# Early attention scores in two pairs of PSUM banks, value-maximum transposes behind the first late scores

### Which function is being tuned?

```python
# 8 batches of 64 query rows (D = 512), context ctx_2048: (8, 1601, 512) = 12808 keys
def _L1_xattn_ref(x, cond, Wq, bq, Wkv, bkv, Wp, bp):   # H = 16 heads, hd = 32
    B, N, C = x.shape
    q = (x @ Wq + bq).reshape(1, B * N, H, hd)
    kv = (cond @ Wkv + bkv).reshape(1, -1, 2, H, hd)
    k, v = (kv[:, :, 0], kv[:, :, 1])
    q = jnp.transpose(q * scale, (0, 2, 1, 3)); k, v = ...   # all (1, H, rows, hd)
    q = _fq_sym(q, axis=-1)      # rounded to 127 steps of the largest magnitude
    k = _fq_sym(k, axis=-1)      # along axis
    v = _fq_sym(v, axis=2)       # one scale per channel, over all keys
    attn = jnp.einsum('bhqd,bhkd->bhqk', q, k)
    attn = jax.nn.softmax(attn.astype(jnp.float32), axis=-1)
    attn = _fq_unsigned(attn, axis=-1)
    out = jnp.einsum('bhqk,bhkd->bhqd', attn, v)
    return jnp.transpose(out, (0, 2, 1, 3)).reshape(B, N, C) @ Wp + bp

x = x + _L0_xattn_ref(_layernorm(x), ctx_2048, ctx_2048, ...)
x = x + _L0_attn_ref(_layernorm(x), ...)
x = x + _L0_ffn_ref(_layernorm(x), ...)
x = x + _L1_xattn_ref(_layernorm(x), ctx_2048, ...)      # the change acts here
x = x + _L1_attn_ref(_layernorm(x), ...)
x = x + _L1_ffn_ref(_layernorm(x), ...)
```

### What was edited?

The keys' transposes move from bank 4 to bank 3, and the values' second bank from 3 to 4. The early scores alternate between banks 6 and 7 (even chunks) and banks 4 and 5 (odd chunks); chunk 1 waits for the last value eviction from bank 4, and chunk m from 2 on waits for the eviction of chunk m - 2. The bank pairs are now passed as (partition, bank, column) views. In the cross-attention block the four transposes of the value maxima come after the second late chunk.

```diff
--- before.py
+++ after.py
@@ -227,7 +227,7 @@
 
     def __init__(self, env, ctx):
         self.env = env
-        self.kbank, self.vbank, self.kTbank = env.bank[0:2], env.bank[2:4], env.bank[4]
+        self.kbank, self.vbank, self.kTbank = env.bank[0:2], (env.bank[2], env.bank[4]), env.bank[3]
         GT, LG = self.GT, self.LG
 
         def sb(name, shape, dt=F32):
@@ -1476,7 +1476,7 @@
         self.v_loaded = [sem(f"v_loaded{i}") for i in range(self.V_RING)]
         self.k_loaded = [sem(f"k_loaded{i}") for i in range(self.RING)]
         self.early_full, self.early_out = sem("early_full"), sem("early_out")
-        self.early_banks = env.psum[:, 5 * BANK:7 * BANK]
+        self.early_banks = [env.psum[:, b * BANK:(b + 2) * BANK].rearrange("p (s k) -> p s k", s=2) for b in (6, 4)]
 
     def loads_of(self, r):
 
@@ -1510,18 +1510,18 @@
         i = (p * self.NR + r) % self.RING
         for side in range(2):
             lanes, n = slice(side * 2 * HD, (side + 1) * 2 * HD), self.side_width(c, side)
-            last = self.env.nc.tensor.matmul(dst[:, side * BANK:side * BANK + n], self.env.qT[lanes, p, :], self.keys[lanes, i, at:at + n], start=True, stop=True)
+            last = self.env.nc.tensor.matmul(dst[:, side, 0:n], self.env.qT[lanes, p, :], self.keys[lanes, i, at:at + n], start=True, stop=True)
         return last
 
     def scores_out(self, dst, src, c, top):
 
         if c == self.COLUMNS - 1:
             n = KEYS % self.CW
-            to, of = dst[:, 0:n], src[:, 0:n]
+            to, of = dst[:, 0:n], src.rearrange("p s k -> p (s k)")[:, 0:n]
         else:
             at = self.columns(c)[1]
             to = dst[:, 0:self.RANGE].rearrange("p (s k) -> p s k", s=2)[:, :, at:at + BANK]
-            of = src.rearrange("p (s k) -> p s k", s=2)
+            of = src
         return self.env.nc.vector.tensor_scalar(to, of, 1.0, None, ALU.mult, ALU.max, accum_out=top)
 
     def load_values(self, eng, n):
@@ -1544,14 +1544,16 @@
 
         if m * self.CW % self.RANGE == 0:
             self.keys_ready(pe, m * self.CW // self.RANGE)
-        if m:
-            pe.wait_ge(self.early_out, m)
-        self.score(self.early_banks, 0, m).then_inc(self.early_full, 1)
+        if m == 1:
+            pe.wait_ge(self.kv.v_ready, KT - 1)
+        if m >= 2:
+            pe.wait_ge(self.early_out, m - 1)
+        self.score(self.early_banks[m % 2], 0, m).then_inc(self.early_full, 1)
 
     def early_scores_out(self, dve, m):
         dve.wait_ge(self.early_full, m + 1)
         r = m * self.CW // self.RANGE
-        self.scores_out(self.first_scores[:, r * self.RANGE:(r + 1) * self.RANGE], self.early_banks, m, self.env.first_max[:, m:m + 1]).then_inc(self.early_out, 1)
+        self.scores_out(self.first_scores[:, r * self.RANGE:(r + 1) * self.RANGE], self.early_banks[m % 2], m, self.env.first_max[:, m:m + 1]).then_inc(self.early_out, 1)
 
 
 def cross_attention(env, loads, delta_weights):
@@ -1642,7 +1644,7 @@
             bias_ready, t_full, t_dve, t_act, pv_done, o_done = (sem(n) for n in ("bias_ready", "t_full", "t_dve", "t_act", "pv_done", "o_done"))
             b_step, o_step = sem("b_step"), sem("o_step")
 
-            s_ps = [env.psum[:, i * CW:(i + 1) * CW] for i in range(2)]
+            s_ps = [env.psum[:, i * CW:(i + 1) * CW].rearrange("p (s k) -> p s k", s=2) for i in range(2)]
             TB = env.bank[4:6]
 
             def by_dve(k):
@@ -1742,12 +1744,13 @@
                             last = nc.tensor.matmul(o_ps(p), pT[j % PB][0:n, m, :], v_, start=t == 0, stop=t == KT - 1)
                         last.then_inc(pv_done, 1)
 
-                    for j in range(ND):
-                        last = nc.tensor.transpose(env.bank[7][:, j * P:(j + 1) * P], env.vmax[:, j * P:(j + 1) * P], env.ident[:])
-                    last.then_inc(vmaxT_full, 1)
                     for k in range(-1, STEPS + LP):
                         for g in to_score(k):
                             score(g)
+                            if g == EARLY_CH + 1:
+                                for j in range(ND):
+                                    last = nc.tensor.transpose(env.bank[7][:, j * P:(j + 1) * P], env.vmax[:, j * P:(j + 1) * P], env.ident[:])
+                                last.then_inc(vmaxT_full, 1)
                             if g == SCALE_AT + 2:
                                 pe.wait_ge(built, 1)
                                 pe.wait_ge(diag_ready, 1)
```

### What does the profiler show before the change?

The page is one execution under the profiler, slowest core; times in us unless marked ns, Lnnn a source line. Parts: engine busy times, 40 slices in busy tenths (PEclk is TensorE's granted clock), DMA queues, the critical chain, the costliest instruction groups (busy, mean ns, idle before and its releaser), DMA issues. The chain is left out here.

```text
span 1337.9 us, 17949 instructions; the slowest of 8 cores (1327.8 to 1337.9 us)
## 1 busy us (share of the span) xinstructions
PE 1212.6 (91%) x6691; PEld 786.2 (59%) x6691; DVE 907.5 (68%) x1719; ACT 404.3 (30%) x621; POOL 396.3 (30%) x356
## 2 busy tenths in 40 slices
PE   6899999999989997999799999979999967977657
PEld 5576576675676785757576666724555552356522
DVE  6567577576586697547875545859999963688831
ACT  2231121121121131212131112106999963710011
POOL 2332232222222332212222222204666631232100
PEclk9899999999999998999899999969999998987769
DMA  9786786777655436313288883648888768893000
GB/s 263 234 243 190 220 271 208 230 236 233 182 139 194 131 110 223 96 48 103 86 279 277 267 262 92 203 135 300 275 293 284 247 213 302 281 295 125 1 5 4
DMA packets 151398, 260.27 MB, mean 195 GB/s; under 512 B 14664, under 2 KB 75208, under 8 KB 151184
## 3 DMA queue, kind: packets, MB, share of 16 engines
q1 hardware_dynamic: 130864, 207.29, 50.1%
q10 hardware_dynamic: 20448, 51.83, 11.6%
HBM read 206.50 MB, written 52.59 MB: 194 GB/s over the span
## 5 line engine op out<-in xcount | busy, mean ns | idle before, releaser
L347 PE MATMUL banks<-kv_w_hi,kv_ctxT_hi 128*128 128x512 f32 x808 | 342.0, 423 | 29.2 <-POOL kv_ctxT_lo L408 16.1
L347 PE MATMUL banks<-kv_w_hi,kv_ctxT_lo 128*128 128x512 f32 x808 | 323.0, 400 | 0.0
L347 PE MATMUL banks<-kv_w_lo,kv_ctxT_hi 128*128 128x512 f32 x808 | 322.6, 399 | 0.0
L423 POOL TENSOR_TENSOR kv_kn<-kv_kn,kv_ks 128x512 f32<-128x512 f32 (+1 forms) x101 | 106.4, 1053 | 416.1 <-DVE kv_kn L467 416.1
L347 PEld LDWEIGHTS banks<-kv_w_hi,kv_ctxT_hi 128*128 128x128 f32 x808 | 156.0, 193 | 95.3 <-issue 49.6
L408 POOL TENSOR_TENSOR kv_ctxT_lo<-kv_ctxT,kv_ctxT_hi 128x512 fp32r<-128x512 f32 (+1 forms) x101 | 131.6, 1303 | 214.9 <-ACT kv_ctxT_hi L379 214.8
L347 PEld LDWEIGHTS banks<-kv_w_hi,kv_ctxT_lo 128*128 128x128 f32 x808 | 155.9, 193 | 36.0
L347 PEld LDWEIGHTS banks<-kv_w_lo,kv_ctxT_hi 128*128 128x128 f32 x808 | 156.6, 194 | 28.7 <-issue 1.1
L459 DVE TENSOR_TENSOR kv_kn<-banks,kv_bias 128x512 f32<-128x512 f32 (+1 forms) x101 | 69.4, 687 | 133.1 <-PE banks L347 133.0
L401 ACT COPY kv_kT<-banks 128x512 f32<-128x512 f32 (+1 forms) x101 | 59.0, 584 | 250.4 <-PE banks L364 250.2
L1513 PE MATMUL banks<-common,qT 64*128 64x512 f32 (+1 forms) x416 | 122.8, 659 | 8.6 <-DVE common L1525 7.0
(11 more groups left out here) (392 smaller groups left out, 1557.8 us busy)
## 6 DMA issues: line engine op xcount, KB each, us to landing
kv_ctxT<-ctxT SPq DMA_DIRECT2D x50, 512.0 KB, 7.9
v_d<-kv_values SPq DMA_DIRECT2D x25, 1024.0 KB, 5.1
k_d<-kv_kT SPq DMA_DIRECT2D x50, 512.0 KB, 6.2
common<-ctxT SPq DMA_DIRECT2D x24, 1024.0 KB, 10.9
common<-ctx ACTq DMA_DIRECT2D x48, 512.0 KB
common<-k_d SPq DMA_DIRECT2D x44, 512.0 KB, 4.6
common<-v_d ACTq DMA_DIRECT2D x22, 544.0 KB, 5.2
common<-L_ffn_Wg SPq DMA_DIRECT2D x8, 1024.0 KB, 8.0
```

What stands on the lines that cost most here:

```text
L347: last = self.env.nc.tensor.matmul(bank, a[:, c, :], b[:, c, f], start=c == 0 and m == 0, stop=c == ND - 1 and m == 2)
L423: nc.gpsimd.tensor_tensor(heads, heads, repeat(self.ks[j % 2][0:n, 0, :].rearrange("p (h a) -> p h a", a=1), 2, HD), ALU.mult).then_inc(se ...
```

### How long did it take before?

| What | Before |
|---|---|
| measured time, median of 3 runs | 1332.59 us (1332.51 to 1333.21) |
| the profiled execution's own time | 1339.59 us |
| its span, slowest core | 1337.9 us (cores 1327.8 to 1337.9) |
| PE busy | 1212.6 us, 91% |
| VectorE busy | 907.5 us, 68% |
| L1513 score matmuls, all | 122.8 us busy, 8.6 us idle before them |
| L1525 score evictions to ca_scores, 67 | 78.7 us busy, 10.3 us idle before them |

### What was expected?

The prediction took the handover between TensorE and VectorE on one shared bank pair as the bound where the change acts. It summed 1332.6 - 7.4 - 0.8 = 1324.4 us, with a range of 1321.5 to 1329.0 us.

### Did it help?

The kernel now needs 0.76% less time.

The changed kernel takes 1322.24 us (median of 4 runs, 1321.75 to 1324.61) against 1332.55 us for the kernel before, run on the same chip (median of 4, 1330.68 to 1333.21). The ratio is 0.9924 with a 95% interval of 0.9911 to 0.9938: 10.3 us faster, and by the interval 8.3 to 11.9 us. Median times in this document leave out executions in which a pair of cores lagged behind the others and made the time over 10 us longer; the experiments' ratios still include one such execution of the kernel before, and in two of them (one pair again, and the clock held up) one of their own.

The account below looks back on a forecast made before the run.

Parts of the forecast that it names:

- Giving the early score chunks two pairs of PSUM banks in turn: Six early score chunks: alternating bank pairs ends the wait for each eviction and removes 7 to 9 us.
- The prediction's sum: Whole kernel: 1332.6 us less 7.4 us for the early chunks and 0.8 us for the transposes, 1324.4 us.
- the prediction's two cases: Early score chunks with two pairs: the last eviction ends near 889.8 us if the clock falls; VectorE ends near 887.5 us otherwise.
- a falling clock: Early score chunks: four chunks of 2.08 us and key transposes end near 888.5 us, the last eviction near 889.8 us.
- a clock that holds: Early score chunks: VectorE bounds them, six evictions of 1.28 us from 878.3 us and small work ending near 887.5 us.
- Banks 3 and 4 changing owners: Keys and values: bank 4 moves from keys to values and bank 3 the other way, changing no wait.
- Moving the value maxima's transposes behind the first late scores: Cross-attention block: 1.09 us of transposes, put behind two chunks, run while VectorE evicts, giving about 0.8 us.
- Nothing took the gain back: Cross attention: bound by TensorE and VectorE, not by loads, so it starts and ends earlier.
- The feared case: Cross attention: key and value loads come no earlier, the block waits, a later clock rise adds: 1336 us; slower 0.03.

Follow-up runs that it names:

- one pair again: The changed kernel with both early pairs set to banks 6 and 7, every chunk waiting for the eviction before it: 1331.1 us, ratio 1.0017 to the kernel before.
- the clock held up: The kernel before with five bf16 matmuls of 512 columns into bank 7 after each of the first five early chunks: 1332.2 us, ratio 1.0010.

### Why was the prediction right, and where its sizes were off?

**Giving the early score chunks two pairs of PSUM banks in turn was said to remove 7 to 9 us; this holds, and it is the main cause of the 10.3 us.** With one shared pair TensorE, which scores a chunk, and VectorE, which evicts it, took turns, 3.44 us a chunk. From the first early eviction to the end of the sixth the kernel before took 18.1 us in the median core, the changed one 10.0 us, 8.1 us less. With one pair put back and all else kept changed, the kernel took 1331.1 us and the stretch 17.5 us; the changed kernel took 1322.24 us. So the alternation is worth 7.5 to 8.1 us of the stretch. The prediction's sum had used 7.4 us.

**The new stretch is shorter than either of the prediction's two cases.** With a falling clock the prediction let four chunks run in a row at 2.08 us each, ending 11.5 us after the first eviction began. The trace has 10.0 us: chunks 2 and 3 took 2.70 us together and chunks 4 and 5 3.78 us, since the clock fell later. It was 0.68 of full speed on average from 870 to 881 us on the slowest core, where the kernel before had 0.50 from 880 to 897 us. With a clock that holds the prediction had 9.2 us. On two of the eight cores all six chunks ran at full clock and the stretch took 8.5 us. That the 7.4 us of the sum came so near is in part luck, as both of its ends were too long: 18.4 us before, the slowest core's, where the median core took 18.1 us in that profile and 17.5 us in two others with a single pair, and 11.0 us after, where it took 10.0 us. These are the windows of the slowest core and of one of the two with full clock (us, busy PE, PEld, DVE, ACT, POOL, granted clock, DMA share, GB/s):

```profile
870.00:881.00 11.00, 7.61 (x26) 2.69 (x24) 9.34 (x17) 0.77 (x2) 1.04 (x1) 0.68 0.72 201
```

```profile
865.00:874.00 9.00, 4.71 (x20) 1.58 (x20) 8.40 (x15) 0.53 (x2) 0.69 (x1) 1.00 0.88 241
```

The first and the last eviction on the core of the second:

```profile
865.11 1.20 DVE L1525 TENSOR_SCALAR_CACHE_REDUCE common<-banks 128x1024 f32<-128x1024 f32 x1
...
872.38 1.22 DVE L1525 TENSOR_SCALAR_CACHE_REDUCE common<-banks 128x1024 f32<-128x1024 f32 x1
```

There VectorE is busy 8.40 of 9.00 us: it is now what bounds the stretch. The Trainium skill, in "TensorE: Matmul & The Clock Gate", Part 1, has TensorE at 1.2 GHz when it has been idle and 2.4 GHz once busy. The levels 0.50 and 1.00 here agree with that.

**Turn-taking and clock are two losses, and the second pair cures most of both.** One pair, with the clock at 0.50 for most of the stretch, takes 16.5 to 18.4 us, core by core. With one pair and five extra matmuls put into each of TensorE's waits, the one core whose clock stayed at 1.00 took 13.9 us. Two pairs take 8.5 us at full clock and 10.0 us where it falls. So at full clock the turns cost 13.9 - 8.5 = 5.4 us, and with one pair the low clock adds about 4 us; both are estimates, as the 13.9 us are of a single core. The prediction priced the two together and didn't split them. The Trainium skill, "PSUM — Partial Sum Buffer", in its summary of rules, says to target a different bank when PSUM is read while a matmul runs. The changed kernel does that, and four of its six evictions on the slowest core are free of waiting.

**Banks 3 and 4 changing owners was said to change nothing, and it changed nothing that can be measured.** With that exchange alone the kernel took 1332.4 us, ratio 0.9982 (0.9941 to 1.0024).

**Moving the value maxima's transposes behind the first late scores was put at 0.8 us; the traces show 1.0 to 1.1 us.** With the transposes put back in front, the gap from the sixth early eviction to the first late one grew by that, cores that began the block at the high clock compared with such cores, and the others with the others. In time that kernel took 1324.2 us (1323.0 to 1325.2); the runs of the changed kernel (1321.75 to 1324.61 us) overlap these, so the time alone doesn't show it. With one pair of banks and the transposes late, the gap was 3.9 us on all eight cores; with two pairs it was 3.1 to 3.2 us on four of them, where TensorE began the block at the high clock. So a part of the gap's 1.5 us belongs to the clock, which the prediction didn't count there.

**Nothing took the gain back, as forecast.** From the seventh late eviction, once the cross-attention block has begun, to the last one both kernels take 164.8 us, so cross attention started earlier and ended earlier. The feared case, loads that come no earlier, didn't happen.

**The sum is short by 2 us.** It said 8.2 us, and 10.3 us were measured. In the profiles of both kernels the early stretch is 8.1 us shorter, 0.7 us more than the sum had, and the gap behind it is 1.5 us shorter and the next six late chunks 0.3 us longer, a net 1.2 us where the sum had 0.8 us. Together that is 8.1 + 1.5 - 0.3 = 9.3 us, inside the interval of 8.3 to 11.9 us. The last 1.0 us has no place of its own. The stages after cross attention were 1.5 us shorter in the profiled execution of after, 259.6 against 261.1 us, but between 261.1 and 261.8 us in those of the four other kernels that were run; whether that is the change or the execution is open.

### What carries over to other kernels?

When one engine fills a buffer and another empties it, and each waits for the other in turn, the period is the sum of both, even if neither is busy for more than about two thirds of it (TensorE 11.48 and VectorE 7.43 of 17 us here); a second buffer lets it come down to the longer of the two. If the engine that fills is TensorE, look at the granted clock of that stretch as well: here it was 0.50 where TensorE waited in turn (slowest core, 880 to 897 us), 0.82 to 1.00 on the eight cores where the waits were filled with other matmuls (868 to 884 us), and 0.68 with the second pair (slowest core), so the second pair gave more than the matmuls' full-speed duration would suggest. Here the free bank was had by exchanging owners, once the last reader of one was done. Small work that nobody waits for goes behind the first work that somebody does wait for.

### What did the runs show of the hardware?

- Five bf16 matmuls of 512 columns took 1.25 us at the full clock (1.00) and 2.26 us at the low one (0.50), in the same kernel. A score chunk took 1.13 us and 2.08 us.
- Filling TensorE's waits with five such matmuls didn't hold the clock for certain. Seven of eight cores still had it at half for some microseconds after the first eviction, after a wait of 1.91 us, and one didn't.
- A difference of 8.5 us ahead of the changed code, between two profiled executions, was no effect of the change. In the four experiments the first early eviction came at 868 to 871 us, with the old banks as with the new ones; it came at 876 us in the one profile of the kernel before, whose time was 7 us longer than its other runs.
- With those extra matmuls the median core took 1321.1 us against 1326.8 us before, yet the slowest core, which is the time, took 1332.2 us against 1332.9 us. Why the cores lay further apart is open.
